# Softmax hand-offs cut from half chunks to PSUM banks, and the next chunk's layer norm moved ahead

### Which function is being tuned?

```python
xn = _layernorm(x, axis=-1)                       # x: (8, 4096, 1024)
x = x + attn(xn, Wq, Wk, Wv, betas, Wo) + ffn(xn, theta, phi, theta_noise, phi_noise)

# attn: 8 heads of 64, the sequence in 16 chunks of 256 rows, scanned in order
def step(carry, inp):
    mem, z = carry
    q_s, k_s, v_s = inp
    sq = elu(q_s) + 1.0
    att_mem = sq @ mem / (sq @ z)
    sk = elu(k_s) + 1.0
    mem = mem + einsum('bhlk,bhlv->bhkv', sk, v_s)
    z = z + sk.sum(axis=-2)
    att_dot = softmax(einsum('bhik,bhjk->bhij', q_s, k_s) * scale, axis=-1)
    att = gate * att_mem + (1.0 - gate) * (att_dot @ v_s)
    return (mem, z), att
# then att @ Wo

# ffn
real = xn @ cos(theta + theta_noise)
imag = xn @ sin(phi + phi_noise)
out = sqrt(real**2 + imag**2)
```

### Which lines change?

Four semaphores of the softmax (`s_sc` scores, `s_mx` maxima, `s_e1` exponentials, `s_pr` scaled probabilities) and two of the transposes (`s_pt`, `s_pte`) count banks, four for each half, where they counted halves. The heads are worked in the order of their banks, the transposed probabilities lie in that order, and each bank has a drain of its own on VectorE and ScalarE. Layer norm for chunk t+1 (`ln_chain` on ScalarE, `bn_xn` on VectorE) is moved from the head of chunk t+1 to the end of chunk t: on VectorE it stands behind `compose_dve(1)` and ahead of the two `ffn_dve`; the memory update follows after them.

```diff
-            for t in range(nch):
-                pp = 2048 * (t % 2)
-                sc.wait_ge(s_ln, t + 1)
...
+            def ln_chain(tt):
+                sc.wait_ge(s_ln, tt + 1)
...
                 for u in range(2):
-                    sc.wait_ge(s_mx, 2 * t + u + 1)
-                    for h in range(8):
...
-                    sc.drain().then_inc(s_e1, 1)
+                    for j in range(4):
+                        sc.wait_ge(s_mx, 8 * t + 4 * u + j + 1)
+                        hj = (4 * j, 4 * j + 2) if j < 2 else \
+                             (4 * (j - 2) + 1, 4 * (j - 2) + 3)
+                        for ib, h in enumerate(hj):
+                            c = 8 * u + 2 * j + ib
+                            sl = pb[2 + j][:, 256 * ib:256 * ib + 256]
+                            sc.activation(e1_bf[:, 2048 * u + 256 * h:
+                                                2048 * u + 256 * h + 256],
+                                          sl, AF.Exp, bias=negms[:, c:c + 1],
+                                          scale=0.125,
+                                          accum_out=den[:, c:c + 1])
+                        sc.drain().then_inc(s_e1, 1)
                     if t >= 1:
                         ffn_evac(sc, t - 1, u)
                         if u == 1:
                             ffn_mag(sc, t - 1, 0)
                             ffn_mag(sc, t - 1, 1)
+                    if u == 1 and t + 1 < nch:
+                        ln_chain(t + 1)
...
                 def pescores(u):
                     t_.wait_ge(s_sk, t + 1)
                     if u == 1:
-                        t_.wait_ge(s_pte, 2 * t + 1)
+                        t_.wait_ge(s_pte, 8 * t + 4)
...
-                    li.then_inc(s_sc, 1)
+                        if ib == 1:
+                            li.then_inc(s_sc, 1)
...
                 def peprobsT(u):
-                    t_.wait_ge(s_pr, 2 * t + u + 1)
-                    for h in range(8):
-                        for kt in range(2):
...
-                    li.then_inc(s_pt, 1)
+                    for j in range(4):
+                        t_.wait_ge(s_pr, 8 * t + 4 * u + j + 1)
...
+                        for ib, h in enumerate(hj):
+                            for kt in range(2):
+                                li = t_.matmul(
...
+                        li.then_inc(s_pt, 1)
...
+            def bn_xn(tt):
...
+                li.then_inc(s_ln, 1)
+                v.wait_ge(s_lnc, tt + 1)
+                if tt >= 1:
+                    v.wait_ge(s_xnt, tt)
+                for u in range(2):
+                    v.tensor_scalar(xn_bf[:, 1024 * u:1024 * (u + 1)],
+                                    x_sb[:, ppn + 1024 * u:
+                                         ppn + 1024 * (u + 1)],
+                                    rstd[:, u:u + 1], negmr[:, u:u + 1],
+                                    ALU.mult, ALU.add).then_inc(s_xa, 1)
...
                 def mx_pr(u):
-                    v.wait_ge(s_sc, 2 * t + u + 1)
                     for j in range(4):
+                        v.wait_ge(s_sc, 8 * t + 4 * u + j + 1)
                         v.reduce_max(negm[:, 8 * u + 2 * j:8 * u + 2 * j + 2],
                                      pb[2 + j][:, :].rearrange(
                                          "p (i c) -> p i c", c=256),
                                      axis=AX.X, negate=True)
-                    v.drain()
-                    v.tensor_scalar_mul(negms[:, 8 * u:8 * u + 8],
-                                        negm[:, 8 * u:8 * u + 8],
-                                        0.125).then_inc(s_mx, 1)
-                    v.wait_ge(s_e1, 2 * t + u + 1)
-                    v.reciprocal(rdb[:, 8 * u:8 * u + 8],
-                                 den[:, 8 * u:8 * u + 8])
-                    v.drain()
-                    for h in range(8):
...
-                    li.then_inc(s_pr, 1)
+                        v.drain()
+                        v.tensor_scalar_mul(negms[:, 8 * u + 2 * j:
+                                                  8 * u + 2 * j + 2],
+                                            negm[:, 8 * u + 2 * j:
+                                                 8 * u + 2 * j + 2],
+                                            0.125).then_inc(s_mx, 1)
+                    for j in range(4):
...
+                        v.wait_ge(s_e1, 8 * t + 4 * u + j + 1)
+                        v.reciprocal(rdb[:, 8 * u + 2 * j:8 * u + 2 * j + 2],
+                                     den[:, 8 * u + 2 * j:8 * u + 2 * j + 2])
+                        v.drain()
...
+                        li.then_inc(s_pr, 1)
 
                 def pte(u):
-                    v.wait_ge(s_pt, 2 * t + u + 1)
                     for j in range(4):
+                        v.wait_ge(s_pt, 8 * t + 4 * u + j + 1)
...
-                        li = v.tensor_copy(dst_, src_)
-                    li.then_inc(s_pte, 1)
+                        v.tensor_copy(dst_, src_).then_inc(s_pte, 1)
...
                 compose_dve(1)
+                if t + 1 < nch:
+                    bn_xn(t + 1)
                 if t >= 1:
                     ffn_dve(v, t - 1, 0)
                     ffn_dve(v, t - 1, 1)
```

More of the change, by code:

```diff
@@ L273, in _ @@
             smv3 = smv[:, :].rearrange("p (u c) -> p u c", c=2)
-            for t in range(nch):
-                pp = 2048 * (t % 2)
-                sc.wait_ge(s_ln, t + 1)
-                sc.activation(lnv[:, :], smv3[:, :, 1:2], AF.Ln, bias=cbias[:, 1:2])
+            def ln_chain(tt):
+                sc.wait_ge(s_ln, tt + 1)
+                sc.activation(lnv[:, :], smv3[:, :, 1:2], AF.Ln,
+                              bias=cbias[:, 1:2])
                 sc.drain()
@@ L286, in _ @@
                 sc.drain().then_inc(s_lnc, 1)
+            for t in range(nch):
+                pp = 2048 * (t % 2)
+                if t == 0:
+                    ln_chain(0)
                 sc.wait_ge(s_mq, t + 1)
@@ L397, in pescores @@
                                   start=True, stop=True)
-                    li.then_inc(s_sc, 1)
+                        if ib == 1:
+                            li.then_inc(s_sc, 1)
                 def peprobsT(u):
-                    t_.wait_ge(s_pr, 2 * t + u + 1)
-                    for h in range(8):
-                        for kt in range(2):
[L404 to L408, removed]
-                    li.then_inc(s_pt, 1)
+                    for j in range(4):
+                        t_.wait_ge(s_pr, 8 * t + 4 * u + j + 1)
+                        hj = (4 * j, 4 * j + 2) if j < 2 else \
+                             (4 * (j - 2) + 1, 4 * (j - 2) + 3)
+                        for ib, h in enumerate(hj):
+                            for kt in range(2):
+                                li = t_.matmul(
+                                    pb[2 + j][:, 256 * ib + 128 * kt:
+                                              256 * ib + 128 * kt + 128],
+                                    pr_bf[:, 2048 * u + 256 * h + 128 * kt:
+                                          2048 * u + 256 * h + 128 * kt + 128],
+                                    ident_sb[:, :], start=True, stop=True)
+                        li.then_inc(s_pt, 1)
                 def pecompose(u):
@@ L417, in pecompose @@
                     bh1 = pb[7] if u == 0 else pb[3]
-                    t_.wait_ge(s_pte, 2 * t + u + 1)
+                    t_.wait_ge(s_pte, 8 * t + 4 * u + 4)
                     t_.wait_ge(s_ve, 2 * t + u + 1)
@@ L422, in pecompose @@
                             b = 64 * (h % 2)
+                            c2 = 2 * (2 * (h % 2) + (h // 4)) + ((h // 2) % 2)
                             li = t_.matmul(bank_ad[b:b + 64, 128 * (h // 2):
@@ L426, in pecompose @@
                                            512 * kt + 64 * h + 64],
-                                      pT_sb[:, 2048 * u + 1024 * kt + 128 * h:
-                                            2048 * u + 1024 * kt + 128 * h + 128],
+                                      pT_sb[:, 2048 * u + 1024 * kt + 128 * c2:
+                                            2048 * u + 1024 * kt + 128 * c2 + 128],
                                       start=(kt == 0 and h <= 1),
@@ L511, in _ @@
             v.drain().then_inc(s_iv, 1)
-            for t in range(nch):
-                pp = 2048 * (t % 2)
-                v.wait_ge(s_x[t % 2], 16 * (t // 2 + 1))
+            def bn_xn(tt):
+                ppn = 2048 * (tt % 2)
+                v.wait_ge(s_x[tt % 2], 16 * (tt // 2 + 1))
                 for u in range(2):
                     v.bn_stats(stat6[:, 12 * u:12 * u + 6],
-                               x_sb[:, pp + 1024 * u:pp + 1024 * u + 512])
+                               x_sb[:, ppn + 1024 * u:ppn + 1024 * u + 512])
                     v.bn_stats(stat6[:, 12 * u + 6:12 * u + 12],
-                               x_sb[:, pp + 1024 * u + 512:
```

(27 more changed lines are left out.)

### Where does the old version spend its time?

How to read it: one execution, slowest core, us unless ns; L and a number is a source line. 1 busy time by engine, 2 the same in 40 slices (tenths; PEclk the granted TensorE clock), 3 DMA queues, 4 the chain that set the end, 5 groups by cost and what they waited for, 6 DMA issues and landing times.

```text
span 1627.1 us, 14798 instructions; the slowest of 8 cores (1620.8 to 1627.1 us)
## 1 busy us (share of the span) xinstructions
PE 754.2 (46%) x5125; PEld 420.9 (26%) x5125; DVE 695.4 (43%) x1439; ACT 339.1 (21%) x828; POOL 222.6 (14%) x129
## 2 busy tenths in 40 slices
PE   0000325554545646455545456464545554555644
PEld 0000213231322323132313223232323232232422
DVE  1000255455454545453544545454545445454441
ACT  0101120212121222212121212222121222121222
POOL 1010000111111110201111111102011111111023
PEclk9999956767686867677776868676776767686777
DMA  9455200010101000010101010000101010100001
GB/s 177 107 109 123 52 0 28 1 54 1 54 1 54 1 19 36 0 54 0 54 0 54 1 54 1 21 34 0 54 1 54 0 54 0 54 0 27 2 1 52
DMA packets 18123, 56.51 MB, mean 35 GB/s; under 512 B 1217, under 2 KB 5249, under 8 KB 18050
## 3 DMA queue, kind: packets, MB, share of 16 engines
q0 software_dynamic: 8000, 20.97, 6.6%
q1 hardware_dynamic: 10050, 34.59, 6.2%
HBM read 41.98 MB, written 16.78 MB: 36 GB/s over the span
## 4 chain that ended last, share of the span: by engine, by line
PE 39%; DVE 30%; DMA 9%; ACT 9%; issue 6%; DVEq 3%; ACTq 3%; POOL 1%; POOLq 0%
PE pb L124 12%; PE pb L464 7%; PE pb L349 6%; DVE pT_sb L619 5%; ACT e_bf L300 5%; DVE negm L590 4%; PE pb L358 3%; PE pb L368 3%; DMA stage<-th 3%; ACTq L304 3%; DVE xnT_sb L549 2%; DVE attT_bf L656 2%; DMA stage<-thn 2%; DMA stage<-phn 2%; DVE out_sb L159 2%
## 5 line engine op out<-in xcount | busy, mean ns | idle before, releaser
L246 POOL TENSOR_TENSOR stage<-fscr 128x1024 f32<-128x1024 bf16 x32 | 62.1, 1941 | 1201.5 <-ACT fscr L139 753.3
L124 PE MATMUL pb<-cos_r,xnT_sb 128*128 128x512 bf16 x512 | 160.2, 483 | 26.0 <-DVE out_sb L671 26.0
L338 PE MATMUL pb<-ident_sb,xn_bf 128*128 128x128 bf16 x256 | 29.8, 310 | 305.2 <-DVE xn_bf L541 305.2
L300 ACT ACTIVATE e_bf<-pb,negms 128x256 bf16<-128x256 f32 x256 | 117.7, 486 | 191.5 <-DVE negms L595 191.5
L619 DVE CAST pT_sb<-pb 128x512 bf16<-128x512 f32 x128 | 79.5, 683 | 177.8 <-PE pb L404 177.8
L139 ACT ACTIVATE fscr<-pb 128x512 bf16<-128x512 f32 x128 | 74.8, 598 | 348.5 <-PE pb L124 339.5
L464 PE MATMUL pb<-wo_r,attT_bf 128*128 128x512 bf16 x256 | 113.9, 624 | 71.8 <-DVE attT_bf L656 71.8
L124 PE MATMUL pb<-sin_r,xnT_sb 128*128 128x512 bf16 x512 | 118.7, 386 | 41.7 <-ACT fscr L139 41.7
L349 PE MATMUL pb<-xnT_sb,wq_b 128*128 128x256 bf16 x512 | 91.5, 363 | 44.9 <-DVE xnT_sb L549 44.9
L455 PE MATMUL pb<-ident_sb,amn_bf 128*128 128x128 bf16 x128 | 18.7, 300 | 192.3 <-DVE amn_bf L647 192.3
L338 PEld LDWEIGHTS pb<-ident_sb,xn_bf 128*128 128x128 bf16 x256 | 26.0, 144 | 306.0 <-issue 306.0
(11 more groups left out here) (89 smaller groups left out, 1120.9 us busy)
## 6 DMA issues: line engine op xcount, KB each, us to landing
x_sb<-x SPq DMA_DIRECT2D x16, 1024.0 KB, 5.8
y<-out_sb SPq DMA_DIRECT2D x16, 1024.0 KB, 5.9
stage<-th POOLq DMA_DIRECT2D x4, 1024.0 KB, 6.8
stage<-thn POOLq DMA_DIRECT2D x4, 1024.0 KB, 8.9
stage<-ph POOLq DMA_DIRECT2D x4, 1024.0 KB, 5.3
stage<-phn POOLq DMA_DIRECT2D x4, 1024.0 KB, 8.7
wq_b<-wq POOLq DMA_DIRECT2D x1, 1024.0 KB, 16.0
wk_b<-wk POOLq DMA_DIRECT2D x1, 1024.0 KB, 22.2
```

Source lines behind the costliest of these rows:

```text
L124: li = t_.matmul(pb[6 + half][:, :], xnT_sb[:, ppf + 256 * dt + 128 * u: ppf + 256 * dt + 128 * u + 128], w_s[:, 1024 * dt + 512 * half: 1 ...
L246: g.tensor_mul(stage[:, 0:1024], fscr[:, 0:1024], fscr[:, 0:1024])
L300: sc.activation(e1_bf[:, 2048 * u + 256 * h: 2048 * u + 256 * h + 256], sl, AF.Exp, bias=negms[:, c:c + 1], scale=0.125, accum_out=den[:, ...
L338: li = t_.matmul(pb[xmap[dt // 2]][:, 128 * (2 * (dt % 2) + u): 128 * (2 * (dt % 2) + u) + 128], xn_bf[:, 1024 * u + 128 * dt: 1024 * u + ...
```

### How long did it take before?

| | us |
|---|---|
| time, median of 2 runs | 1627.62 (1625.26 to 1629.99) |
| the profiled execution's own time | 1628.87 |
| its span on the slowest core | 1627.1 |
| PE busy / weight loads | 754.2 (46%) / 420.9 (26%) |
| DVE busy | 695.4 (43%) |
| ACT busy | 339.1 (21%) |
| POOL busy | 222.6 (14%) |
| chain that ended last | PE 39%, DVE 30%, DMA 9%, ACT 9%, issue 6% |

### Did it help?

The kernel now needs 3.6% less time.

The changed kernel takes 1570.85 us (median of 9 runs) against 1628.97 us (median of 8) for the kernel before beside it: a ratio of 0.964, 95% interval 0.9625 to 0.9655, or 58 us less. One of the nine executions took 1601.26 us, with four cores at a lower granted clock; the ratio leaves it out. The profiled execution took 1572.86 us, with spans of 1561.3 to 1570.0 us on the cores.

What follows compares the result with a forecast made beforehand. No engine was taken as full; a chain of hand-offs, about 88.8 us a chunk, bounds the kernel. Savings of 4.8 us less 1.2 leave 3.6 on some 15 chunks, 54 us in all: 1574 us expected, between 1555 and 1600.

Steps and rivals of the forecast that it cites:

- The mechanism of the forecast: Softmax and transposes: VectorE, ScalarE and TensorE form a chain of hand-offs about 88.8 us long; handing over by banks shortens its links.
- Half 0: Softmax of half 0: exponentials end 1.0 us sooner, scalings stay hidden, transposes overlapping copies give 0.8 us; 1.8 us together.
- the sum: Per chunk: 1.8 us in half 0, 2.2 and 0.8 us in half 1, together 4.8, less 1.2 for layer norm.
- Half 1: Softmax of half 1: maxima, exponentials and scalings all stand on the chain; 2.2 us saved, its transposes' 0.8 us counted apart.
- The other 1.0 us: Softmax exponentials: ScalarE starts after about 1.0 us instead of 2.8, less drain gaps, so they end about 1.0 us sooner.
- Transposes and copies: After the softmax: TensorE's transposes, 1.06 us, overlap VectorE's copies and give 0.8 us in each half.
- The border: Between chunks: moved layer norm leaves all 1.7 us of ScalarE's chain idle, where 0.46 was; about 1.2 us lost.
- 15 chunks of 3.6 us: Whole kernel: net saving of 3.6 us on each of some 15 chunks, 54 us in all.
- The strongest way to the other side: Bank hand-offs between VectorE and ScalarE cost half a microsecond extra, eight times a chunk: about 1635 us; within 2%, chance 0.16.
- the drain gap: ScalarE's exponentials in the softmax: a gap of about 0.26 us paid on each bank.

### Why was the prediction right?

The forecast was 1574 us, from a saving of 4.8 us a chunk in the softmax and its transposes less 1.2 us at the border between chunks; the measured time is 1570.85 us, against 1628.97 us before. **The main cause is that VectorE, ScalarE and TensorE hand the softmax over bank by bank and so work at the same time.** With the same hand-offs and the layer norm in its old place the kernel takes 1560.81 us (ratio 0.960 to the kernel before); with the moved layer norm alone it takes 1642.35 us (1.009). So the one part brings more than the whole gain and the other costs. The mechanism of the forecast held; that the total came so close, 58 us gained where 54 were forecast, is in part luck, as the parts show. "Half" is one of the two halves of 128 rows of a chunk, and the measured savings are means of 13 middle chunks.

- **Half 0, forecast 1.8 us, measured 2.03.** ScalarE's exponentials, for which TensorE's sin products wait, were to end 1.0 us sooner, and the transposes were to overlap the copies. From the first reduction the exponentials start 1.03 us later where it was 2.83, and their row is 0.83 us longer, nearly all of it by three drains, which makes the 1.0 us. Another 0.2 us were not in the sum: with the scores handed over by bank too, the first reduction starts 0.60 us behind the first score matmul instead of 0.82. With the exponentials held until all maxima of a half are there, the kernel takes 1615.17 us, 44 us more than the changed kernel.
- **Half 1, forecast 2.2 us, measured 1.48.** Of it 1.2 us were to come from scalings no longer standing behind the exponentials. That held: from the last bank's reciprocal to the memory term's it is 0.67 us, where it was 1.85 from the reciprocal of all; with all scalings held until the last exponential the kernel takes 1610.92 us, and this stretch grows by 1.92 us (three banks' reciprocals and scalings). The other 1.0 us was mis-sized. The sum priced the small multiply of the maxima at the 0.17 us it took before, when it came after GpSimd's addition had ended. Now it comes during that addition, takes 1.10 us in most chunks and 0.97 in the mean, and the exponentials start 0.9 us late: from the first reduction to the last reciprocal it is 6.67 us against 6.72 before. With GpSimd's work there cut to 8 columns the multiply takes 0.17 us, and the stretch is 0.90 us shorter. Here, too, the first reduction starts 0.24 us sooner behind the score matmuls, which the sum did not have.
- **Transposes and copies, forecast 0.8 us in each half, measured 0.67.** The forecast took three quarters of the 1.06 us of the 16 transposes. But they start 0.056 us apart and each takes 0.22 us by the trace, so that only the starts of the last twelve come off, 0.67 us. With the copies held until all transposes are done, the two stretches take 0.65 and 0.67 us more; yet the time is only 8 to 12 us above the changed kernel's, for the later scores then miss most of GpSimd's addition.
- **A loss that the sum did not have: 0.63 us in half 1**, from the product with v to the output projection. The `m2t` product (gate times reciprocals, in the memory term) takes 1.33 us where it took 0.69, since it now falls into GpSimd's square of the feed-forward; with that work cut it takes 0.69 again.
- **The border, forecast 1.2 us lost, measured 1.14.** VectorE's idle time for ScalarE's layer-norm chain rose from 0.46 to 1.68 us, because the memory update that had covered it now comes last, and TensorE's transposes wait for it. The stretch from the output addition to the next chunk's transposes went from 10.16 to 11.30 us, and with the layer norm put back it returns to 10.19.

Together the middle chunks are 3.0 us shorter (85.96 against 88.97), not 3.6: the terms that were missed, 0.9 and 0.6 us of meeting GpSimd, were in part made good by the 0.4 us of sooner reductions and by 0.6 us in stretches that are TensorE's in the main (feed-forward of half 1 by 0.19, next transposes to scores by 0.30, output projection by 0.11), which the forecast did not have either. Why TensorE was quicker there was not tried; the 0.6 us, some 8 us in all, is the part of the gain that no experiment ties to the hand-offs. The forecast also took all chunks as equal. From first transposes to next, the first chunk gained 6.9 us (70.25 against 77.12): it has no feed-forward products that hide its scalings, and with the scalings held it loses 3.7 us, twice what a middle chunk loses. The stretch behind the last chunk's transposes gained 5.0 us, and the start up to the first transposes 1.9 us. The latter lies ahead of the change and is not shown to be an effect of it: up to there the cores of one execution differ by 7 to 8 us (176.5 to 184.1 us before, 176.4 to 183.3 after), and the slowest core is another one in each trace. So 15 chunks of 3.6 us came near the truth by a smaller gain in the middle and a larger one at both ends.

The strongest way to the other side was a hand-off that costs half a microsecond more than the drain gap, eight times a chunk. It did not come. ScalarE idles 0.16 us between banks, and from one exponential to the next across a bank it is 0.71 us against 0.45 within: a bank costs 0.26 us, as the forecast had it. VectorE's last reciprocal starts 0.12 us behind ScalarE's last instruction in both kernels (983.89 against 983.77, and 1018.43 against 1018.31 before), so the hand-over itself costs no more than it did.

The three holds, of the exponentials, the scalings and the copies, cost 44, 40 and 8 us, more together than the whole gain. Each keeps the price of working by bank, the drains and the more numerous small operations, and gives up only what it pays for; they are signs that each start counts, and no shares of the 58 us. The hand-over of the scores by bank was not taken out by itself, and no more was the order of the heads.

The Trainium skill, page "SBUF — State Buffer", section "Who interferes with whom", says that VectorE and GpSimd share one pair of SBUF ports as an exclusive lock: an operation of VectorE in a two-port mode, or one with two inputs in SBUF beside a GpSimd instruction that reads SBUF, is blocked until the GpSimd instruction that started first has ended. The trace agrees: the small multiply ends 0.02 us behind GpSimd's addition (979.12 against 979.10), and `m2t`, with both inputs in SBUF, ends 0.55 us behind GpSimd's square (1007.48 against 1006.93), while a reduction during the same addition keeps its 0.69 us. The kernel before has it too, in a place where it cost nothing. There one scaling of 0.28 us took 1.92 us (1004.31 to 1006.23) and ended 0.08 us behind GpSimd's square, so that the eight scalings of half 0 took 3.29 us, where those of half 1 took 1.66:

```profile
1003.13 3.29 DVE L606 TENSOR_SCALAR pr_bf<-e_bf,rdb 128x256 bf16<-128x256 bf16 x8
...
1004.22 1.93 POOL L246 TENSOR_TENSOR stage<-fscr 128x1024 f32<-128x1024 bf16 x1 [44.15 <-ACT fscr L139]
```

The price of meeting GpSimd could thus have been read before the forecast. The cut of GpSimd's work shows the cause; that it is a lock on ports, and not something else of GpSimd, is the page's word.

### What carries over to other kernels?

When several engines do one stage in turn and none is full, hand the work over in the smallest piece that each engine already finishes as a unit; price it as the start that comes sooner, less what each piece costs in drains, plus the tail that becomes shorter, and count only what the next engine in the chain is waiting for. When a block of work is moved ahead, look at what had covered its waits and at every other thing that its reader waits for: here the normalised rows came earlier and nobody could use them before the memory update, so putting the layer norm back made the kernel faster still. A small VectorE operation on the chain that moves in time can move into a GpSimd instruction; look at the timeline of both engines at the new place, not at the old duration, and at operations of the same kind that already meet GpSimd.

### What did the runs show of the hardware?

- A multiply of 2 fp32 elements per partition took 1.10 us instead of 0.17 while GpSimd added two fp32 tiles, an fp32 product of two SBUF tiles 1.33 us instead of 0.69 beside GpSimd's square, and a bf16 scaling of 256 columns 1.92 us instead of 0.28 beside another; a reduction from PSUM kept its 0.69 us.
- A drain between two banks on ScalarE cost 0.26 us from start to start (0.71 us against 0.45), of which the trace shows 0.16 us as idle time.
- Sixteen transposes of 128x128 took 1.06 us; they started 0.056 us apart and each took 0.22 us, so a quarter of them was done after 0.39 us.
- TensorE's sin products took 3.61 us for 16 in most chunks, in all but one of the kernel before, there behind a wait of 2.58 us in the chunk shown. In two experiments they took 5.30 us in many chunks, behind waits of 3.03 to 3.43 us (the granted clock was 0.68 in one). The wait alone does not sort them: one wait of 3.13 us was followed by 3.61 us, and one of 2.47 us by 5.11 us. Where it happened, the delay counted nearly twice: half 0 lost 3.3 us for 1.7 us of later start.
- The same 32 matmuls of the feed-forward took 6.90 us in some chunks and 8.2 to 8.8 us in most others of one execution, where the granted clock was lower (1.00 against 0.84 in two neighbouring chunks); the mean over 13 chunks went from 7.06 to 8.63 us between kernels. What sets it was not tried. It moved the totals by up to 0.9 us a chunk, as much as single terms here, so those were judged by their own stretch and not by the total.
